# An order of work in fused cross-attention and mixture of experts: reciprocal before maxima, the router a step later, the shared pieces behind attention

### What does this kernel compute?

```python
def attention(q, k, v):
    scaled = jnp.einsum('bsd,bse->bde', q, k) * 256 ** -0.5
    attn = softmax(scaled, axis=1)
    return jnp.einsum('bde,bse->bsd', attn, v)

def ffn(x):                                     # x: 2048 x 256
    y, g = jnp.split(x @ shared_gw.T, 2, axis=-1)
    shared = silu(g) * y @ shared_dw.T          # 352 wide
    scores = sigmoid(x @ gate_w.T)              # 8 experts
    _, topk_idx = jax.lax.top_k(scores + gate_bias, 2)
    w = take_along_axis(scores, topk_idx, axis=-1)
    w = w / sum(w, axis=-1, keepdims=True)
    for e in range(8):
        we = sum(where(topk_idx == e, w, 0.0), axis=-1)
        g_e, u_e = jnp.split(x @ up_w[e].T, 2, axis=-1)      # 176 wide
        out = out + (silu(g_e) * u_e) @ down_w[e].T * we[:, None]
    return shared + out

x = x + attention(layernorm(x), ctx, ctx)
x = x + ffn(layernorm(x))
```

### What was edited?

The reciprocal of the softmax sums and the next tile's maxima go to the start of VectorE's step; GpSimd computes vT before rstd; q is computed a step earlier in the pipeline; the router's logits come one step later and share a bank with zT; the router has four batches of four tiles (before three of four and two of two); all sixteen early shared pieces follow attention, one a step, with the up part ahead of the downs; the expert weights' up parts are split one a step, and the downs every second step; four small filler matmuls stand in every attention step.

```diff
-    BATCHES = [(0, 4), (4, 8), (8, 12), (12, 14), (14, 16)]
+    BATCHES = [(0, 4), (4, 8), (8, 12), (12, 16)]
...
-        inside_gu = bank[4]
-        ps_o, logits = bank[5][:, 0:D], bank[5][:, D:D + E]
-        zT = bank[6][:, 0:D]
+        ps_o = bank[5][:, 0:D]
+        zT, logits = bank[6][:, 0:D], bank[6][:, D:D + E]
...
-        STEPS = range(-2, NT + 5)
+        STEPS = range(-3, NT + 3)
...
-        INSIDE = 6
-
-        def inside(p):
-            n, odd = divmod(p - 5, 2)
-            return n if 0 <= n < INSIDE and not odd else None
-
+        STEPS = range(STEPS.start, NT + PAUSE)
 
         def after(p):
-            return INSIDE + p - NT if NT <= p < STEPS.stop else None
-
-        REST = range(INSIDE + STEPS.stop - NT, PAUSE)
+            return p - NT if p >= NT else None
...
             for p in STEPS:
-                if live(p - 1) or live(p + 2):
-                    deviations(p)
                 if live(p):
                     values(p)
+                if up_split(p - 1) is not None:
+                    expert_low(up_split(p - 1))
+                for t in range(NT):
+                    if SEND_STEP.get(t) == p:
+                        scatter(t)
+                if live(p - 1) or live(p + 3):
+                    deviations(p)
...
+            def from_z_bank(p):
+
+                if live(p - 3):
+                    act.wait_ge(zt_done, p - 2)
+                if live(p - 4):
+                    act.wait_ge(lg_done, p - 3)
+                    nc.scalar.activation(el[:, p - 4, :], logits, ACT.Exp, scale=-1.0).then_inc(el_done, 1)
+                if live(p - 3):
+                    k = p - 3
+                    copy(zTh[:, :, k * P:(k + 1) * P], zT.rearrange("p (c t) -> p c t", c=DC)).then_inc(zh_done, 1)
...
             for p in STEPS:
+                if live(p):
+                    inverse_sums(p)
+                if live(p + 1):
+                    maxima(p + 1, 0)
+                    maxima(p + 1, 1)
                 if live(p - 1):
                     add_attention(p - 1)
                 n_mv = statistics(p)
                 if n_mv:
                     plus_eps(p, n_mv)
-                if live(p + 1):
-                    maxima(p + 1, 0)
-                if live(p):
-                    inverse_sums(p)
+                if p == 1:
+                    dve.wait_ge(const_done, 8)
+                routing(p)
+                if 0 <= p < DC:
+                    shared_high(p)
+                if down_split(p - 1) is not None:
+                    down_low(down_split(p - 1))
                 if n_mv:
                     minus_means(p)
...
+                if batch(p, 2) == len(BATCHES) - 1:
+                    pad_rows()
+                if after(p):
                     shared_piece(after(p) - 1)
-            pad_rows()
-            for n in range(REST.start - 1, PAUSE):
-                shared_piece(n)
-                if n == REST.start - 1:
+                if batch(p - 1, 2) == len(BATCHES) - 1:
                     slot_table()
+            shared_piece(PAUSE - 1)
...
             def shared_piece(n):
+                piece_up(n)
                 piece_downs(n)
-                piece_up(n)
...
-                if inside(p) is not None:
-                    shared_piece(inside(p))
-                elif live(p) and p < 5:
+                z_bank(p)
+                if live(p):
                     keep_warm(FILL)
-                if live(p - 3):
-                    route_logits(p - 3)
-                if live(p - 2):
-                    z_T(p - 2)
                 if after(p) is not None:
                     shared_piece(after(p))
-                r = batch(p, 1)
+                r = batch(p - 1, 1)
                 if r is not None:
                     ranks(r)
                 if live(p):
                     attend(p)
```

More of the change, by code:

```diff
@@ L221, in xattn_moe_kernel @@
         FILL = 4
-        FILL_Z = 2
         XG = [(0, 1), (1, 2), (2, 4), (4, 8), (8, 16)]
@@ L228, in x_ready @@
             return x_in[[i for i, (a, b) in enumerate(XG) if a <= k < b][0]], 16
-        def part_step(r, part):
-            last = BATCHES[r][1] - 1
-            return last + part + (4 if last < NT - GT else 3)
         def batch(p, part):
-            of = [r for r in range(len(BATCHES)) if part_step(r, part) == p]
+            of = [r for r in range(len(BATCHES)) if BATCHES[r][1] - 1 + 4 + part == p]
             return of[0] if of else None
@@ L242, in sending @@
             at = []
-            for r, (a, b) in enumerate(BATCHES):
+            for a, b in BATCHES:
                 for t in range(a, b):
-                    at.append(max(part_step(r, 2), at[-1] + 1 if at else 0))
+                    at.append(max(b + 6, at[-1] + 1 if at else 0))
             return {t: p for t, p in enumerate(at) if p <= NT}
@@ L254, in xattn_moe_kernel @@
         EARLY, LATE = range(PAUSE), range(PAUSE, len(PIECES))
-        INSIDE = 6
-        def inside(p):
-            n, odd = divmod(p - 5, 2)
-            return n if 0 <= n < INSIDE and not odd else None
+        STEPS = range(STEPS.start, NT + PAUSE)
         def after(p):
-            return INSIDE + p - NT if NT <= p < STEPS.stop else None
-        REST = range(INSIDE + STEPS.stop - NT, PAUSE)
+            return p - NT if p >= NT else None
         DOWNS = {n: [] for n in PIECES}
         for t in range(NT):
-            n = SC * (t // GT) + t % GT + SC + 1
-            DOWNS[max(n, INSIDE) if t < GT else n + (1 if n < INSIDE + GT + 1 else 0)].append(t)
+            DOWNS[SC * (t // GT) + t % GT + SC + 1].append(t)
         def gu(n):
-            return inside_gu if n < INSIDE else (s_gu if n in EARLY else late_gu)[n % 3]
+            return (s_gu if n in EARLY else late_gu)[n % 3]
         def dn(t):
@@ L298, in xattn_moe_kernel, with up_split, down_split @@
         LATE_SPLIT = 2
-        def splitting(p):
-            e, odd = divmod(p - FIRST_SPLIT, 2)
-            return (e if 0 <= e < LAST else None), odd
+        def up_split(p):
+            e = p - FIRST_SPLIT
+            return e if 0 <= e < LAST else None
+        def down_split(p):
+            e, odd = divmod(p - FIRST_SPLIT - 1, 2)
+            return e if 0 <= e < LAST and not odd else None
         ESTEPS = range(SLOTS + 3)
@@ L476, in deviations @@
                 j = p % 2
-                n0, n1 = int(not live(p - 1)), 1 + int(live(p + 2))
+                n0, n1 = int(not live(p - 1)), 1 + int(live(p + 3))
                 if live(p - 3):
                     pool.wait_ge(z_done, p - 2)
-                if live(p):
-                    pool.wait_ge(q_done, p + 1)
-                pool.wait_ge(var_done, p + 3)
+                if live(p + 1):
+                    pool.wait_ge(q_done, p + 2)
+                pool.wait_ge(var_done, p + 4)
                 nc.gpsimd.tensor_tensor(rstd[:, j, n0:n1], ve[:, j, n0:n1], mhalf[:, n0:n1], ALU.pow).then_inc(rstd_done, 1)
@@ L503, in _ @@
             for p in STEPS:
-                if live(p - 1) or live(p + 2):
-                    deviations(p)
                 if live(p):
                     values(p)
+                if up_split(p - 1) is not None:
[5 more added lines that the diff above has]
+                    deviations(p)
+                if p == -3:
+                    prepare()
                 if p == -2:
-                    prepare()
-                if p == -1:
                     gate_split()
@@ L513, in _ @@
                     shared_low(p - 1)
+                if p == -1:
+                    z_tails()
                 if p == 0:
-                    z_tails()
-                if p == 1:
                     make_pad()
[L518 to L523, removed]
             for t in range(len(SEND_STEP), NT):
@@ L584, in normalised @@
                 j = p % 2
-                act.wait_ge(nm_done, p + 3)
-                if live(p + 2):
-                    k = p + 2
+                act.wait_ge(nm_done, p + 4)
+                if live(p + 3):
+                    k = p + 3
                     if k >= 2:
@@ L602, in _ @@
                     exponentials(p, 1)
-                if live(p - 3):
-                    act.wait_ge(lg_done, p - 2)
-                    nc.scalar.activation(el[:, p - 3, :], logits, ACT.Exp, scale=-1.0).then_inc(el_done, 1)
-                if live(p - 2):
[L607 to L614, removed]
-                if inside(p) is not None:
-                    shared_piece(inside(p))
+                if p <= NT:
+                    from_z_bank(p)
+                if live(p + 2) or live(p - 2):
+                    normalised(p - 1)
+                if p > NT:
+                    from_z_bank(p)
+                if up_split(p) is not None:
+                    expert_high(up_split(p), False)
+                if down_split(p) is not None:
+                    expert_high(down_split(p), True)
                 if after(p) is not None:
                     shared_piece(after(p))
```

(47 more changed lines are left out.)

### What does the profiler show before the change?

One profiled execution on the slowest core, in us unless ns is written; L12 is line 12 of the kernel. 1 busy time (PEld: TensorE's weight loads), 2 busy tenths in 40 slices (PEclk: granted clock), 3 DMA queues, 4 the chain that ended last, 5 costly groups with the idle time before them and its releaser, 6 DMA issues.

```text
span 272.4 us, 5458 instructions
## 1 busy us (share of the span) xinstructions
PE 218.8 (80%) x1445; PEld 187.1 (69%) x1445; DVE 173.6 (64%) x626; ACT 131.1 (48%) x406; POOL 123.8 (45%) x160
## 2 busy tenths in 40 slices
PE   7669897878698649566389599999999999999820
PEld 7436665654566538466278588999999999899710
DVE  2586778897878744635073589777767777424690
ACT  2634878668495722101001465666666666414520
POOL 5354434257676764655500014454444544511691
PEclk9977998997959956859869899999999999999985
DMA  6899993112211111121422024444444443149431
GB/s 171 269 341 342 327 284 86 39 39 87 76 61 64 41 63 41 61 104 62 165 102 64 20 65 128 131 136 135 135 133 141 130 139 120 65 173 417 178 135 58
DMA packets 23773, 36.27 MB, mean 133 GB/s; under 512 B 4320, under 2 KB 19552, under 8 KB 23360
## 3 DMA queue, kind: packets, MB, share of 16 engines
q1 hardware_dynamic: 20336, 26.36, 30.6%
q0 software_dynamic: 3408, 9.57, 9.7%
HBM read 22.02 MB, written 13.89 MB: 132 GB/s over the span
## 4 chain that ended last, share of the span: by engine, by line
PE 53%; DVE 20%; issue 9%; POOL 5%; ACT 5%; DMA 3%; SPq 2%; POOLq 1%; DVEq 0%; ACTq 0%
PE bank L1081 8%; PE bank L979 8%; PE bank L981 7%; PE bank L980 7%; PE bank L1010 6%; DMA sul_raw<-shared_upT 3%; PE bank L1137 3%; PE bank L1155 3%; POOL rstd L484 2%; PE bank L994 2%; POOL vT L493 2%; ACT att L577 2%; PE bank L1164 2%; DVE dnl L846 2%; PE bank L1169 2%
## 5 line engine op out<-in xcount | busy, mean ns | idle before, releaser
L531 POOL DMA_INDIRECT expert_out<-att,yi x39 | 37.6, 963 | 67.8 <-ACT att L543 67.8
L471 POOL DMA_INDIRECT slot_rows<-z_all,desti x32 | 32.1, 1003 | 16.6 <-DVE desti L777 8.4
L1081 PE MATMUL bank<-sd,s_hm 128*128 128x256 f32 (+1 forms) x96 | 28.1, 442 | 12.7 <-DVE x_all L838 12.7
L1010 PE MATMUL bank<-att,vT 128*64 128x256 f32 x128 | 20.7, 450 | 17.2 <-POOL vT L493 17.2
L1081 PEld LDWEIGHTS bank<-sd,s_hm 128*128 128x128 f32 (+1 forms) x96 | 20.3, 223 | 16.4 <-DVE s_hm L829 11.8
L979 PE MATMUL bank<-zTh,suh 128*128 128x256 f32 (+1 forms) x96 | 31.6, 329 | 0.0
L979 PE MATMUL bank<-uph,xh 128*128 x78 | 29.3, 376 | 1.8 <-DVE xl L929 1.4
L484 POOL TENSOR_TENSOR rstd<-ve,mhalf 128x2 f32<-128x2 f32 (+1 forms) x19 | 12.5, 658 | 36.9 <-DVE ve L695 35.2
L577 ACT ACTIVATE att<-bank,nb 128x256 f32<-128x256 f32 x64 | 29.1, 464 | 0.0
L980 PE MATMUL bank<-zTl,suh 128*128 128x256 f32 (+1 forms) x96 | 28.0, 292 | 0.0
L981 PE MATMUL bank<-zTh,sul 128*128 128x256 f32 (+1 forms) x96 | 27.9, 291 | 0.0
(11 more groups left out here) (136 smaller groups left out, 611.4 us busy)
## 6 DMA issues: line engine op xcount, KB each, us to landing
cr<-slot_rows SPq DMA_DIRECT2D x39, 136.0 KB
y_all<-expert_out SPq DMA_DIRECT2D x3, 1024.0 KB, 10.3
upl_raw<-up_wT SPq DMA_DIRECT2D x4, 704.0 KB, 4.9
cr<-ctx_kv SPq DMA_DIRECT2D x16, 128.0 KB, 3.9
crT<-ctx_kvT SPq DMA_DIRECT2D x16, 128.0 KB, 2.9
dnl_raw<-down_wT SPq DMA_DIRECT2D x4, 512.0 KB, 5.8
out<-x_all SPq DMA_DIRECT2D x16, 128.0 KB, 1.7
slot_rows<-pad_tile SPq DMA_DIRECT2D x8, 136.0 KB
```

The lines of the kernel that those rows point to most:

```text
L471: nc.gpsimd.indirect_dma_start(slot_rows, bass.IndirectOffsetOnAxis(ap=desti[:, k, t:t + 1], axis=0), z_all[:, t, :], None).then_inc(sent, 16)
L531: nc.gpsimd.indirect_dma_start(expert_out, bass.IndirectOffsetOnAxis(ap=yi[:, t:t + 1], axis=0), ys[t % 3], None).then_inc(y_out[t % 3], 16)
L1010: last = mm(ps_o[b * S:(b + 1) * S, :], vT[:, j, c, b, :], att[:, j, m:m + D], start=(c == 0), stop=(c == DC - 1))
L1081: last = mm(dn(t), s_hm[0:m, g % 2, c, s], sd[0:m, c, :], start=(c == 0), stop=(c == SC - 1))
```

### What were the times without the change?

| what | value |
|---|---|
| median of 3 runs | 273.95 us (273.63 to 276.99) |
| profiled execution: its own time | 274.2 us |
| its span | 272.4 us |
| TensorE (PE) busy | 218.8 us, 80% of the span |
| VectorE (DVE) busy | 173.6 us, 64% |
| ScalarE (ACT) busy | 131.1 us, 48% |
| GpSimd (POOL) busy | 123.8 us, 45% |
| mean granted TensorE clock | 0.889 of full speed |

### Did it help?

The kernel now needs 5.5% less time.

The changed kernel takes 259.67 us (median of 10 executions, 256.18 to 261.25) against 273.67 us (10 executions) before: a ratio of 0.945, 95% interval 0.940 to 0.951, so 5.5% faster. One more execution of the changed kernel on record took 263.73 us. The profiled execution took 258.75 us, its span is 257.0 us.

A forecast was written before the change was run, and what follows sets the result against it. The prediction took attention to be bound by a loop through four engines, no engine full, and the stretch behind it largely by waits for the router's steps. Sum: 274 - 10 (attention) + 5 (moved pieces) = 269 us, between 261 and 280 us.

The forecast's parts named there:

- Attention 10 us earlier: Attention stretch: a step of about 4.9 us, so attention ends some 10 us earlier, near 89 us.
- a broken loop through rstd and vT: Attention steps: vT before rstd and the reciprocal before the maxima break the four-engine loop behind the 5.6 us period.
- the router's later step as a cost to be hidden: Behind attention: the router's extra step is hidden behind the pieces, the last scatter coming before the last piece.
- Six pieces out of attention and behind it, a net cost of 5 us: Behind attention: six more pieces cost TensorE 20 us, idle time takes up most, net 5 us stays.
- The price: Six added pieces: 12 matmuls each of about 0.28 us, some 3.4 us a piece or 20 us.
- The overlap: Behind attention: TensorE's 16 us of idle time takes up most of the six pieces' 20 us.
- The term put at nothing: Behind attention: the ten pieces already there took 52.8 us; the sum gives no saving on them.
- as forecast: Experts and tail: from 152.4 us on nothing changes.
- its strongest counter: Waits behind attention stay and six pieces cost 20 us, or step stays 5.3 us: about 280 us; slower over 2%: 0.20.

### Why was the prediction right about the direction and wrong about the size?

The prediction was 269 us, between 261 and 280 us, as 274 - 10 + 5; measured were 259.67 us.

**Attention 10 us earlier: right in size.** The last attention matmuls begin 10.9 us earlier (86.65 for 97.56 us), and the step is 4.96 us where about 4.9 us was forecast. In part this is luck: without the filler matmuls of the later attention steps, which the prediction left out, the changed kernel's last attention matmuls begin only 8.5 us earlier (89.04 us).

**The reason given for it, a broken loop through rstd and vT: half right.** The forecast was that each step waits in a loop (GpSimd's rstd, then vT, the attention matmuls, VectorE's addition and statistics, the next rstd), and that vT ahead of rstd breaks it. The loop is there in the chain of waits of the kernel before (start us, us, what):

```profile
43.02 0.62 POOL vT L493
43.68 1.13 PE bank L1010 x8
44.83 0.42 DVE x_all L726
...
47.46 0.58 DVE tidx L750 x4
48.23 0.59 DVE dnl L846
...
49.35 0.60 POOL rstd L484
50.04 0.62 POOL vT L493
```

In the changed kernel's chain of two steps from 35 us on, neither rstd nor vT stands.

But the prediction took the order as enough, and the router's later step as a cost to be hidden. It was hidden: the first load of rows for the experts is issued at 125.96 us, and the last piece ends at 135.5 us. But the new order alone, put into the kernel before, takes 327.52 us: the reciprocal at the head of VectorE's step waits for exponentials that stand on ScalarE behind q and z, which wait for the end of VectorE's step before. The step of slack that the change gives q (a step earlier) and z (a step later) opens this second loop. With the slack and without the new order the kernel takes 289.33 us (ratio 1.049, some 13 us slower than before), and with GpSimd's old order alone put back (rstd before vT) 306.72 us; both then wait in loops that go through ScalarE's q and z or its exponentials, which the named loop does not. So the changed kernel needs the new order, and the new order alone makes the kernel before slower. That order and slack together are enough is not shown: no run put both into the kernel before and nothing else.

One more part of VectorE's order was overlooked: the change also moves the router's arithmetic (up to tidx above) and the split of the down weights (dnl) from ahead of the variance to behind it. In the step shown they take most of the time from 46.24 to 48.82 us, and from the addition to rstd it is 4.5 us, for 2.4 us in the step behind it (51.86 to 54.22 us). No run moves them alone, so how much of the 10.9 us is theirs stays open.

The Trainium skill, page "PSUM — Partial Sum Buffer", section "Engine vs sequencer instructions", says that the queues of ScalarE, VectorE and GpSimd are strictly first in, first out. The traces agree: with the new order alone VectorE idled 41.4 us between 30 and 140 us for the exponentials, with later work in its stream.

**Six pieces out of attention and behind it, a net cost of 5 us: this is the step that failed.** It was wrong in three of its terms. The price: a piece was put at 12 matmuls of 0.28 us, 3.4 us or 20 us for six, by the lengths of single matmuls; but these overlap, 24 of them take 3.1 us at full clock in the changed kernel's trace, so that six pieces come to some 9 us by estimate. The overlap: the 16 us in which TensorE idled behind attention were to take up most of that, and took up nothing. With the six pieces moved in the kernel before (and fillers) TensorE idles 18.3 us there for 16.6 us, and the stretch takes 64.4 us for 55.1 us, 9.3 us more; in the changed kernel it takes 50.9 us for 42.1 us with six of the pieces put back into attention, 8.8 us more. The term put at nothing: that the ten pieces which always stood there would take as long as before. With ten pieces behind attention, but the rest of the change, the stretch takes 42.1 us where the kernel before takes 55.1 us, 13.0 us less. So with 9 us more and 13 us less it came out 4.2 us shorter (50.9 for 55.1 us), not 5 us longer, and that difference of 9 us is the error of the forecast. From the first expert tile on nothing changed, as forecast (119.6 for 120.0 us).

**What the gain consists of.** The main cause of the 14 us is that the work behind attention goes through faster: at an equal number of pieces that stretch is 13.0 us shorter, and attention only 2.2 us. The run that shows it is the changed kernel with six pieces put back into attention: it takes 259.78 us, as good as the same as with the pieces behind attention (259.67 us), and 13.5 us less than before. Its last attention matmuls begin only 2.2 us earlier than before (95.37 for 97.56 us), and the stretch behind them, with the same ten pieces, is 13.0 us shorter. In that stretch TensorE worked 38.5 us and idled 16.6 us before; now it works 31.2 us, at a granted clock of 0.95 for 0.76, and idles 10.9 us:

```profile
97.56:152.62 55.06, 38.48 (x215) 33.51 (x215) 25.43 (x96) 7.80 (x20) 22.02 (x22) 0.76 0.23 79
PE bank L1081 <- DVE x_all L838: 11.4, 4, 5.4
```

These are the kernel before's window and TensorE's largest wait in it, for VectorE's additions (us in total, times, longest us). With ten pieces and the rest of the change TensorE's waits for VectorE's results for the pieces are 5.0 us there, and another 4.9 us are the wait for the experts' first rows. The new order is needed for the gain but isn't shown to be its source: without it the changed kernel is about 27 us slower (47 us with GpSimd's old order alone), but put alone into the kernel before it leaves the stretch behind attention at 55.1 us. Moving the pieces only shifts time: attention ends 8.7 us earlier, and the stretch behind it takes 8.8 us longer. Moved in the kernel before, with its old order and with fillers, they make it slower, 282.38 us: close to the 280 us that the prediction gave for its strongest counter, and what the move does without the rest.

**The clock.** In the stretch behind attention the granted clock is 0.93, before 0.77, as a mean over its two levels of 2.4 and 1.2 GHz. The lower one can be read from a group of six down matmuls of the kernel before, on TensorE's timeline (start us, us):

```profile
136.94 2.90 PE L1081 MATMUL bank<-sd,s_hm 128*128 128x256 f32 x6 [5.41 <-DVE x_all L838]
```

After 5.4 us without work they take 2.90 us, at a granted clock of 0.50 from 136.9 to 139.9 us; the same six take 1.46 us at 106.92 us in the changed kernel, where TensorE had worked until then. Here fewer waits thus pay twice: with the same ten pieces TensorE idles 5.7 us less, and it works 7.3 us less at the higher clock. The Trainium skill, page "TensorE: Matmul & The Clock Gate", section "What's actually happening", says that a monitor sets this clock by how busy the engine has been, and the trace agrees. The fillers' clock by itself isn't the cause: without the fillers of the later attention steps it falls from 0.97 to 0.80 there, and the kernel still takes 263.96 us. The fillers, which the prediction left out, are worth 4 to 6 us of the gain.

**What stays open.** Which edit makes the 13 us by which the stretch behind attention is shorter at ten pieces. The up part ahead of the downs is worth some 4 us by one run without an interval (263.86 us with the downs first), the four batches nothing that can be measured (260.97 us with five), the new order alone nothing there (55.1 us). The router's later step with its shared bank, the new places of the weight splits and scatters, and the router's arithmetic behind the variance were never tried alone. The kernel with the pieces inside also had the ranks ahead of the piece and no later fillers, so its parts can't be told apart further.

### What carries over to other kernels?

In a software pipeline over engines with streams of their own, draw each loop from an operation back to itself through every stream's program order, not through the data alone: moving an operation to the head of a step helps only if what it waits for doesn't stand, on its own engine, behind something made at the tail of the step before. Give such a product a step of slack together with the new order; here the change without the new order was some 13 us slower than the kernel before, the new order alone 54 us slower, and the whole change 14 us faster. Price work that is moved on TensorE by the distance from the first to the last matmul of groups in a row, since the single lengths overlap (1.55 us a piece here, not 3.4 us). And don't count idle time as room for moved work before its waits are known: here 16 us of it took up none of 9 us.

### What did the runs show of the hardware that had not been expected?

A wait of ScalarE stands in the stretch behind attention in several of these kernels without a releaser that the trace names. In the changed kernel the chain shows 5.06 us from 116.12 us on as another core or an unknown queue, before ScalarE's next activation at 121.20 us; in the kernel before, ScalarE sits idle until 135.17 us although TensorE's last matmul of the piece ended at 131.5 us. It was not tried what releases it. It is there before and after, but it doesn't cost the same:

```profile
135.17 0.38 ACT L553 ACTIVATE s_sg<-bank 128x256 f32<-128x256 f32 x1 [8.42 <-remote]
121.20 0.65 ACT L543 ACTIVATE s_sg<-bank 96x256 f32<-96x256 f32 x2 [8.48 <-remote]
```

In the kernel before (first line) the next work in TensorE's order were down parts, and it stood idle 5.41 us, until 136.94 us, nearly half of its 11.4 us of such waits. In the changed kernel (second line) up parts stand ahead of the downs, TensorE works on them from 117.74 us on, and its waits from there to the next downs at 122.97 us are 0.55 and 1.31 us. So this wait is a part of the difference, as read from two traces. The run with the downs first can't settle how much, as its trace shows no such wait.
